# A third order of the list of steps in a macaron block (MoE FFN, linear attention, MoE FFN)

**Profiler page.** One profiled execution on the slowest core, in us unless ns is written; L12 is line 12 of the kernel. 1 busy time (PEld: TensorE's weight loads), 2 busy tenths in 40 slices (PEclk: granted clock), 3 DMA queues, 4 the chain that ended last, 5 costly groups with the idle time before them and its releaser, 6 DMA issues.

```text
span 520.4 us, 8106 instructions
## 1 busy us (share of the span) xinstructions
PE 427.4 (82%) x2599; PEld 338.1 (65%) x2599; DVE 363.8 (70%) x790; ACT 276.6 (53%) x560; POOL 172.7 (33%) x253
## 2 busy tenths in 40 slices
PE   6995997869989099698889988977699999987860
PEld 6773775769988076455665565555399899865740
DVE  5869785798777036949599575658777978457954
ACT  3664874637565037523954652461367665765730
POOL 3624783170000025425412082076210100178810
PEclk8997999988999679979999998979989999998875
DMA  6279632565768911010100010001376674233201
GB/s 185 72 223 251 179 109 100 203 233 200 257 213 312 364 42 41 6 25 11 32 1 0 1 43 0 0 26 48 135 258 243 218 233 172 75 89 98 79 17 40
DMA packets 50815, 62.92 MB, mean 121 GB/s; under 512 B 7771, under 2 KB 36820, under 8 KB 50774
## 3 DMA queue, kind: packets, MB, share of 16 engines
q1 hardware_dynamic: 45892, 53.07, 31.1%
q0 software_dynamic: 3072, 6.30, 4.2%
q10 hardware_dynamic: 1810, 3.04, 1.7%
HBM read 19.84 MB, written 19.43 MB: 75 GB/s over the span
## 4 chain that ended last, share of the span: by engine, by line
PE 32%; issue 21%; POOL 16%; DVE 16%; DMA 7%; ACT 4%; SPq 2%; ACTq 0%; POOLq 0%; DVEq 0%
POOL sorted L1587 9%; POOL g L1602 5%; PE psA L703 4%; PE psA L705 4%; PE psA L704 4%; PE psB L703 3%; PE psB L705 3%; PE psB L704 3%; PE psC L963 2%; DMA results<-yb 2%; PE psB L914 2%; DVE x L1431 2%; DMA sorted<-wvT 2%; DVE hh L1361 2%; DVE bst L1189 1%
## 5 line engine op out<-in xcount | busy, mean ns | idle before, releaser
L1364 DVE TENSOR_TENSOR hl<-hid,hh 128x1024 fp32r<-128x1024 f32 x70 | 86.0, 1233 | 12.0 <-ACT hh L1096 10.3
L1089 ACT ACTIVATE hid<-psA,cols 128x512 f32<-128x512 f32 (+1 forms) x128 | 65.9, 581 | 23.4 <-DVE hl L1364 13.4
L1587 POOL DMA_INDIRECT sorted<-tok,di x48 | 54.4, 1134 | 49.2 <-DVE di L1339 35.5
L703 PE MATMUL psB<-hh,W 128*128 128x512 f32 (+1 forms) x128 | 47.3, 370 | 9.0 <-DVE hl L1364 8.5
L1602 POOL DMA_INDIRECT g<-results,di x24 | 24.9, 1038 | 81.1 <-DMA results<-yb 73.8
L1567 POOL TENSOR_SCALAR ve<-mv 128x4 f32<-128x4 f32 x20 | 7.2, 359 | 131.4 <-DVE mv L1192 131.1
L1602 POOL DMA_INDIRECT g<-results,dy x24 | 30.7, 1279 | 53.5 <-DMA results<-yb 46.7
L704 PE MATMUL psB<-hl,W 128*128 128x512 f32 (+1 forms) x128 | 45.2, 353 | 0.0
L705 PE MATMUL psB<-hh,W 128*128 128x512 f32 (+1 forms) x128 | 45.0, 352 | 0.0
L1089 ACT ACTIVATE hid<-psA,cols_d 128x256 f32<-128x256 f32 x88 | 34.6, 479 | 15.3 <-PE psA L705 13.1
L703 PE MATMUL psB<-hh,Wd 128*128 128x256 f32 x88 | 26.8, 304 | 18.1 <-issue 15.1
(11 more groups left out here) (257 smaller groups left out, 1231.7 us busy)
## 6 DMA issues: line engine op xcount, KB each, us to landing
Wd<-W SPq DMA_DIRECT2D x44, 512.0 KB, 3.1
sorted<-tok SPq DMA_DIRECT2D x1, 7552.0 KB, 22.4
xb<-sorted SPq DMA_DIRECT2D x38, 128.0 KB, 2.6
results<-yb SPq DMA_DIRECT2D x38, 128.0 KB, 2.6
pb<-gate_table SPq DMA_DIRECT2D x16, 256.0 KB, 3.7
stage<-in_L_ffn_w_dram SPq DMA_DIRECT2D x14, 256.0 KB, 4.9
sorted<-wvT ACTq DMA_DIRECT2D x1, 2432.0 KB, 8.8
out_dram<-x SPq DMA_DIRECT2D x4, 256.0 KB, 2.3
```

The lines of the kernel that those rows point to most:

```text
L703: nc.tensor.matmul(o, ah, bh, start=start, stop=False)
L1089: last = nc.scalar.activation(hid[:, u % 2, q * width:(q + 1) * width], ps(st)[:, q * width:(q + 1) * width], ACT.Gelu, bias=bias)
L1364: nc.vector.tensor_tensor(hl[:, u % HS, :], hid[:, u % 2, :], hh[:, u % HS, :].bitcast(F32), ALU.subtract)\
L1587: nc.gpsimd.indirect_dma_start(xs[ix(r)], bass.IndirectOffsetOnAxis(di[:, ix(r), k, j:j + 1], 0), tok[:, j, :], None)\
```

**Old kernel.**

- time, median of 3 runs: 518.67 us (518.17 to 519.73)
- profiled execution: 522.21 us, span 520.4 us
- TensorE busy: 427.4 us, 82%
- VectorE busy: 363.8 us, 70%
- ScalarE busy: 276.6 us, 53%
- GpSimd busy: 172.7 us, 33%
- mean granted TensorE clock: 0.921

**Reference program.**

```python
x = x + 0.5 * ffn(layernorm(x))        # FFN1
x = x + attention(layernorm(x))
x = x + 0.5 * ffn(layernorm(x))        # FFN2

def ffn(x):
    logits = (x @ gate_w + gate_b) / 0.9
    keep = the two largest of 8 logits
    p = softmax(where(keep, logits, -inf))
    h = gelu(einsum('bsd,edf->bsef', x, w1) + b1)      # exact gelu
    out = einsum('bse,bsed->bsd', p, einsum('bsef,efd->bsed', h, w2) + b2)
    return layernorm(out) * ln_g + ln_b

def attention(x):                                      # 16 heads of 64
    q, k, v = x @ wq + bq, x @ wk + bk, x @ wv + bv
    qm, km = elu(q) + 1, elu(k) + 1
    kv = einsum('nshd,nshm->nhmd', km, v)
    z = 1 / (einsum('nlhd,nhd->nlh', qm, km.sum(1)) + 1e-6)
    return einsum('nlhm,hmf->nlf', einsum('nlhd,nhmd,nlh->nlhm', qm, kv, z), wo) + bo
```

**Change tried.** Only the list ORDER is replaced; no step is added or taken away. In it:

- `fill` (zeroing `tok` and filling `sorted2`) moves from between `yt.29` and `low.32`, the end of FFN1's sparse units, to behind `ksum.1`, in attention batch 1.
- At the start `W.0` stands behind `stats.f1.0` and `W0.0`, `bias.A` behind the first gate; `fill1`, `wv` and `wo` stand behind `up.4`, `W.5` and `down.4`; `exp.f1.1` stands ahead of the scatters, and `slots.f1.1` behind `mix.3`.
- The attention features (`K`, `Q`, `Kf`, `Qf`), the gathers, the dense units of FFN2 and the stores stand in other places.

```diff
 ORDER = """
-W.0 stats.f1.0 W0.0 bias.A norm.f1.0 stats.f1.1 W0.1 W.1 stats.f1.2 xl.f1.0 stats.f1.3 norm.f1.1 xT.f1.0.C heat.-1.0 heat.-1.1
...
-xl.f1.3 exp.f1.0 W.3 logits.f1.2 soft.f1.0 low.2 logits.f1.3 probsT.f1.D top.f1.1.0 pb.f1 top.f1.1.1 fill1 Wl.3 top.f1.1.2 up.4
-wv down.1 up.5 W.4 W.5 top.f1.1.3 low.3 mix.1 route.f1.1.D consts table.f1 slots.f1.1 scatter.f1.0 scatter.f1.1 scatter.f1.2
-scatter.f1.3 wo scatter.f1.4 scatter.f1.5 scatter.f1.6 scatter.f1.7 scatter.f1.8 exp.f1.1 scatter.f1.9 scatter.f1.10 low.4 Wl.4
-down.2 mix.3 low.5 up.6 down.3 up.7 wvT.0.C up.8 low.6 W.6 down.4 Wl.5 down.5 up.9 mix.5 scatter.f1.11 low.7 low.8 Wl.6 W.7
...
-low.30 low.31 down.29 up.32 xb.33 yt.28 down.30 xb.34 yt.29 fill low.32 gather.f1.1.0 shift.f1.2 yt.30 up.33 down.31 down.32
-low.33 up.34 yt.31 K.0.0 low.34 yt.32 down.33 down.34 yt.33 yt.34 K.0.1 Kf.0.0 gather.f1.1.1 Kf.0.1 Q.0.0 kv.0.0 Qf.0.0
...
+stats.f1.0 W0.0 W.0 norm.f1.0 stats.f1.1 W0.1 stats.f1.2 norm.f1.1 route_consts xT.f1.0.C W.1 xl.f1.0 W.2 heat.-1.0 stats.f1.3
+gate.f1.0.D heat.-1.1 bias.A norm.f1.2 up.0 xl.f1.1 logits.f1.0 xT.f1.1.C up.1 gate.f1.1.D top.f1.0.0 xl.f1.2 top.f1.0.1
...
+soft.f1.0 logits.f1.2 low.1 low.2 W.4 logits.f1.3 probsT.f1.D top.f1.1.0 down.0 top.f1.1.1 top.f1.1.2 pb.f1 top.f1.1.3 exp.f1.0
+up.4 fill1 exp.f1.1 consts scatter.f1.0 down.1 Wl.3 scatter.f1.1 low.3 W.5 wv route.f1.1.D up.5 up.6 scatter.f1.2 mix.1 table.f1
+scatter.f1.3 scatter.f1.4 low.4 Wl.4 scatter.f1.5 down.2 scatter.f1.6 scatter.f1.7 mix.3 down.3 slots.f1.1 scatter.f1.8
+scatter.f1.9 low.5 Wl.5 wvT.0.C up.7 up.8 down.4 wo W.6 down.5 scatter.f1.10 down.6 up.9 up.10 down.7 down.8 low.6 mix.5 low.7
...
+low.30 xb.32 down.29 low.31 xb.33 yt.28 yt.29 up.32 up.33 gather.f1.1.1 down.30 low.32 xb.34 yt.30 down.31 down.32 shift.f1.2
+low.33 low.34 up.34 yt.31 gather.f1.1.2 yt.32 K.0.0 down.33 down.34 yt.33 yt.34 K.0.1 Kf.0.0 kv.0.0 Kf.0.1 Q.0.0 K.0.2 kv.0.1
...
+gather.f1.3.3 norm.att.2 Q.1.3 kv.1.3 Kf.1.3 xT.att.2.A kvout.1 kt.1.2 ksum.1 fill top1.f1.3 Qf.1.0 Qf.1.1 Qf.1.2 kt.1.3 Qf.1.3
...
```

More of the change, by code:

```diff
@@ L65 @@
 ORDER = """
-W.0 stats.f1.0 W0.0 bias.A norm.f1.0 stats.f1.1 W0.1 W.1 stats.f1.2 xl.f1.0 stats.f1.3 norm.f1.1 xT.f1.0.C heat.-1.0 heat.-1.1
-up.0 xT.f1.1.C gate.f1.0.D route_consts W.2 Wl.1 up.1 xl.f1.1 xl.f1.2 logits.f1.0 gate.f1.1.D xT.f1.2.C norm.f1.2 top.f1.0.0
-norm.f1.3 up.2 xT.f1.3.C top.f1.0.1 up.3 gate.f1.2.D down.0 top.f1.0.2 low.0 Wl.2 top.f1.0.3 logits.f1.1 low.1 gate.f1.3.D
-xl.f1.3 exp.f1.0 W.3 logits.f1.2 soft.f1.0 low.2 logits.f1.3 probsT.f1.D top.f1.1.0 pb.f1 top.f1.1.1 fill1 Wl.3 top.f1.1.2 up.4
@@ L70 @@
-wv down.1 up.5 W.4 W.5 top.f1.1.3 low.3 mix.1 route.f1.1.D consts table.f1 slots.f1.1 scatter.f1.0 scatter.f1.1 scatter.f1.2
-scatter.f1.3 wo scatter.f1.4 scatter.f1.5 scatter.f1.6 scatter.f1.7 scatter.f1.8 exp.f1.1 scatter.f1.9 scatter.f1.10 low.4 Wl.4
-down.2 mix.3 low.5 up.6 down.3 up.7 wvT.0.C up.8 low.6 W.6 down.4 Wl.5 down.5 up.9 mix.5 scatter.f1.11 low.7 low.8 Wl.6 W.7
-down.6 down.7 mix.7 down.8 low.9 wvT.1.C prep up.10 low.10 low.11 VW.0.C picks down.9 up.11 up.12 VW.1.C down.10 W.8 mix.9
@@ L74 @@
[L74 to L77, removed]
@@ L78 @@
-yt.20 up.24 down.22 low.24 shift.f1.1 yt.21 xb.26 up.25 yt.22 down.23 low.25 xb.27 yt.23 up.26 down.24 xb.28 up.27 low.26
-down.25 yt.24 xb.29 low.27 yt.25 up.28 low.28 down.26 up.29 xb.30 down.27 yt.26 xb.31 up.30 xb.32 yt.27 low.29 up.31 down.28
-low.30 low.31 down.29 up.32 xb.33 yt.28 down.30 xb.34 yt.29 fill low.32 gather.f1.1.0 shift.f1.2 yt.30 up.33 down.31 down.32
-low.33 up.34 yt.31 K.0.0 low.34 yt.32 down.33 down.34 yt.33 yt.34 K.0.1 Kf.0.0 gather.f1.1.1 Kf.0.1 Q.0.0 kv.0.0 Qf.0.0
-gather.f1.1.2 K.0.2 Q.0.1 kv.0.1 kt.0.1 gather.f1.1.3 Kf.0.2 kv.0.2 kt.0.2 K.0.3 Q.0.2 Qf.0.1 Kf.0.3 kt.0.3 Q.0.3 shift.f1.3
@@ L83 @@
[L83 to L111, removed]
@@ L112 @@
-finish.f2.2 fstat.f2.3 finish.f2.3 down.69 accT.f2.C
+stats.f1.0 W0.0 W.0 norm.f1.0 stats.f1.1 W0.1 stats.f1.2 norm.f1.1 route_consts xT.f1.0.C W.1 xl.f1.0 W.2 heat.-1.0 stats.f1.3
+gate.f1.0.D heat.-1.1 bias.A norm.f1.2 up.0 xl.f1.1 logits.f1.0 xT.f1.1.C up.1 gate.f1.1.D top.f1.0.0 xl.f1.2 top.f1.0.1
+norm.f1.3 Wl.1 top.f1.0.2 Wl.2 xT.f1.2.C low.0 top.f1.0.3 up.2 logits.f1.1 xl.f1.3 W.3 gate.f1.2.D xT.f1.3.C up.3 gate.f1.3.D
+soft.f1.0 logits.f1.2 low.1 low.2 W.4 logits.f1.3 probsT.f1.D top.f1.1.0 down.0 top.f1.1.1 top.f1.1.2 pb.f1 top.f1.1.3 exp.f1.0
@@ new lines @@
+up.4 fill1 exp.f1.1 consts scatter.f1.0 down.1 Wl.3 scatter.f1.1 low.3 W.5 wv route.f1.1.D up.5 up.6 scatter.f1.2 mix.1 table.f1
+scatter.f1.3 scatter.f1.4 low.4 Wl.4 scatter.f1.5 down.2 scatter.f1.6 scatter.f1.7 mix.3 down.3 slots.f1.1 scatter.f1.8
+scatter.f1.9 low.5 Wl.5 wvT.0.C up.7 up.8 down.4 wo W.6 down.5 scatter.f1.10 down.6 up.9 up.10 down.7 down.8 low.6 mix.5 low.7
+wvT.1.C low.8 Wl.6 mix.7 low.9 up.11 scatter.f1.11 VW.0.C down.9 picks W.7 low.10 low.11 mix.9 down.10 VW.1.C up.12 down.11 prep
@@ new lines @@
+VW.2.C W.8 Wl.7 up.13 up.14 low.12 W.9 VW.3.C down.12 down.13 mix.11 up.15 Wl.8 low.13 bvwo.0.C mix.13 Wl.9 low.14 low.15
+down.14 xb.16 bvwo.1.C down.15 shift.f1.0 xb.17 up.16 mix.15 xb.18 fstat.f1.0 low.16 accT.f1.C up.17 xb.19 up.18 down.16 xb.20
+low.17 low.18 kbias up.19 xb.21 yt.16 low.19 down.17 finish.f1.0 up.20 xb.22 up.21 low.20 down.18 yt.17 stats.att.0 down.19
+xb.23 up.22 yt.18 low.21 xb.24 low.22 yt.19 up.23 gather.f1.1.0 down.20 down.21 norm.att.0 xb.25 yt.20 up.24 soft.f1.1 low.23
@@ new lines @@
+down.22 xT.att.0.C xl.att.0 yt.21 low.24 xb.26 down.23 up.25 xb.27 up.26 yt.22 yt.23 shift.f1.1 low.25 xb.28 down.24 down.25
+yt.24 up.27 low.26 xb.29 down.26 yt.25 low.27 low.28 up.28 xb.30 up.29 yt.26 down.27 low.29 down.28 yt.27 xb.31 up.30 up.31
+low.30 xb.32 down.29 low.31 xb.33 yt.28 yt.29 up.32 up.33 gather.f1.1.1 down.30 low.32 xb.34 yt.30 down.31 down.32 shift.f1.2
+low.33 low.34 up.34 yt.31 gather.f1.1.2 yt.32 K.0.0 down.33 down.34 yt.33 yt.34 K.0.1 Kf.0.0 kv.0.0 Kf.0.1 Q.0.0 K.0.2 kv.0.1
@@ new lines @@
+Q.0.1 K.0.3 kt.0.1 Q.0.2 gather.f1.1.3 Q.0.3 kv.0.2 Qf.0.0 Kf.0.2 kt.0.2 Qf.0.1 Kf.0.3 kt.0.3 gather.f1.2.0 Qf.0.2 Qf.0.3
+comb.f1.1 ksum.0 fstat.f1.1 kv.0.3 top1.f1.1 gather.f1.2.1 gs.0 finish.f1.1 den.0.0 stats.att.1 denz.0 kvout.0 den.0.1 G.0 z.0.0
+heat.0.1 z.0.1 heat.0.0 norm.att.1 xT.att.1.A z.0.2 gather.f1.2.2 out.0.0 z.0.3 K.1.0 gather.f1.2.3 shift.f1.3 qz.0.0
+gather.f1.3.0 qz.0.1 K.1.1 xl.att.1 out.0.1 out.0.2 top1.f1.2 K.1.2 gather.f1.3.1 K.1.3 qz.0.2 kv.1.0 kv.1.1 outc.0 out.0.3
+qz.0.3 Kf.1.0 Q.1.0 Q.1.1 comb.f1.2 Q.1.2 Kf.1.1 kt.1.1 fstat.f1.2 kv.1.2 Kf.1.2 finish.f1.2 gather.f1.3.2 stats.att.2
@@ new lines @@
+gather.f1.3.3 norm.att.2 Q.1.3 kv.1.3 Kf.1.3 xT.att.2.A kvout.1 kt.1.2 ksum.1 fill top1.f1.3 Qf.1.0 Qf.1.1 Qf.1.2 kt.1.3 Qf.1.3
+oT.0 den.1.0 xl.att.2 comb.f1.3 K.2.0 K.2.1 fstat.f1.3 den.1.1 K.2.2 att.0 K.2.3 kv.2.0 kv.2.1 finish.f1.3 Kf.2.0 stats.att.3
+Kf.2.1 kt.2.1 denz.1 gs.1 Kf.2.2 Kf.2.3 norm.att.3 G.1 Q.2.0 z.1.0 stats.f2.0 kv.2.2 xT.att.3.A exp.f2.0 Q.2.1 z.1.1 out.1.0
+z.1.2 qz.1.0 z.1.3 xl.att.3 out.1.1 norm.f2.0 Q.2.2 scatter.f2.0 kt.2.2 out.1.2 qz.1.1 qz.1.2 qz.1.3 xT.f2.0.A Qf.2.0 Q.2.3
@@ new lines @@
+gate.f2.0.A Qf.2.1 ksum.2 xl.f2.0 kv.2.3 Qf.2.2 scatter.f2.1 kt.2.3 logits.f2.0 top.f2.0.0 top.f2.0.1 outc.1 top.f2.0.2
+top.f2.0.3 gs.2 route.f2.0.A scatter.f2.2 out.1.3 K.3.0 den.2.0 slots.f2.0 Qf.2.3 Kf.3.0 att.1 soft.f2.0 den.2.1 oT.1 stats.f2.1
+kvout.2 G.2 K.3.1 norm.f2.1 K.3.2 kv.3.0 xT.f2.1.A denz.2 kv.3.1 Kf.3.1 z.2.0 kt.3.1 scatter.f2.3 Kf.3.2 K.3.3 qz.2.0 kt.3.2
+Kf.3.3 qz.2.1 kt.3.3 z.2.1 out.2.0 logits.f2.1 qz.2.2 top.f2.1.0 gate.f2.1.A z.2.2 out.2.1 z.2.3 Q.3.0 Q.3.1 out.2.2 out.2.3
@@ new lines @@
+qz.2.3 top.f2.1.1 outc.2 top.f2.1.2 top.f2.1.3 route.f2.1.A Qf.3.0 att.2 stats.f2.2 Qf.3.1 oT.2 slots.f2.1 Q.3.2 norm.f2.2
+scatter.f2.4 scatter.f2.5 xl.f2.1 Qf.3.2 Q.3.3 ksum.3 kv.3.2 xT.f2.2.A scatter.f2.6 kv.3.3 Qf.3.3 gate.f2.2.A shift.f2.0
+scatter.f2.7 logits.f2.2 den.3.0 top.f2.2.0 exp.f2.1 top.f2.2.1 top.f2.2.2 top.f2.2.3 scatter.f2.8 scatter.f2.9 heat.3.0
+route.f2.2.A slots.f2.2 gs.3 den.3.1 denz.3 G.3 qz.3.0 qz.3.1 kvout.3 qz.3.2 scatter.f2.10 heat.3.1 table.f2 xl.f2.2 soft.f2.1
+z.3.0 z.3.1 z.3.2 shift.f2.1 qz.3.3 z.3.3 out.3.0 out.3.1 out.3.2 xb.35 out.3.3 soft.f2.2 dest.f2 outc.3 up.35 xb.36 low.35
@@ new lines @@
+att.3 oT.3 xb.37 up.36 low.36 shift.f2.2 down.35 up.37 xb.38 low.37 down.36 yt.35 scatter.f2.11 xb.39 up.38 down.37 exp.f2.2
+stats.f2.3 yt.36 xb.40 up.39 yt.37 low.38 xb.41 up.40 low.39 xb.42 down.38 down.39 low.40 norm.f2.3 xb.43 up.41 low.41 yt.38
+xT.f2.3.C up.42 xl.f2.3 down.40 logits.f2.3 top.f2.3.0 top.f2.3.1 top.f2.3.2 shift.f2.3 xb.44 gate.f2.3.C top.f2.3.3 low.42
+yt.39 up.43 down.41 yt.40 xb.45 exp.f2.3 up.44 low.43 down.42 xb.46 up.45 yt.41 low.44 xb.47 yt.42 up.46 xb.48 down.43 down.44
@@ new lines @@
+yt.43 low.45 low.46 xb.49 up.47 low.47 yt.44 up.48 soft.f2.3 down.45 xb.50 down.46 low.48 up.49 xb.51 yt.45 probsT.f2.C low.49
```

(8 more changed lines are left out.)

**Effect.** New time over old: 0.9587, so faster.

The new order takes 500.11 us (median of ten runs, 495.29 to 505.07), against 520.21 us for the kernel before, measured again beside it (515.99 to 523.85). The ratio is 0.9587, with a 95% interval of 0.9536 to 0.9637: by the ratio about 21.5 us less (0.0413 x 520.21). The ratio leaves out executions in the slower of the chip's two states, such as three of the ten after, so the medians of all, 20.1 us apart, give a little less. The profiled execution took 503.65 us, 3.5 us more than the median, so its single times are read with that in mind.

The account below looks back on a forecast made before the run. Where the change acts, the kernel was taken as bound by one DMA filling `sorted2` with zeros, 22.4 us to land. Sum: 518.7 - 14.6 - 1 = 503 us, one more for the clock: 502 us, range 497 to 508.

Parts of the forecast that it names:

- The term of 14.6 us: End of FFN1: TensorE's 14.61 us wait ahead of `down.34` is on the path of everything that follows; 14.6 us gained.
- The term of 1 us for the clock: In the gap at the end of FFN1: the clock of 0.63 there may give one more us.
- The stores stood behind the fill in one queue: End of FFN1: small result stores behind the fill on its queue cannot land; ScalarE's copy to `yb` waits 14.18 us.
- The fill fits into attention: Attention, 236 to 330 us: DMA share is only 0.04, TensorE busy 84.59 of 94 us; the fill's bytes fit there.
- The feared loss: `norm.f2.0` on ScalarE waits for nearly all the fill: 14.6 us gained, 22.4 lost, about 526 us; chance of slower 0.03.
- about 6 us of slack: `kvout.1` to `norm.f2.0`: 29.4 us apart, fill needs 22.4 us and its memset under 1 us; about 6 us left.
- The start, forecast as about 1 us of gain: At the start: scatters begin at about the same time, `exp.f1.1` leaves their middle; 0 to 2 us, 1 us likely.

**Why the prediction was right.**

The forecast was 502 us: 518.7 us, less the 14.6 us that TensorE waited at the end of FFN1, less 1 us for the new start, less 1 us for the clock, with the fill hidden in attention.

**The main cause.** The zero fill of the second sorted buffer, 7.5 MB in one DMA, stood in SyncE's DMA queue ahead of the last result stores of FFN1. The first store behind it, issued at 160.33 us, took 22.0 us and landed with the fill, at about 182 us; with the fill moved away, the stores there took 1.8 us (median). The copy that reuses that store's buffer waited 14.18 us, TensorE 14.61 us with it, and every later step too. With the fill alone moved into attention, the old order went from 519.57 to 502.76 us (ratio 0.9688); with the fill alone put back, the new order went back to 518.52 us (0.9963 of the kernel before, an interval that holds 1). The same step acts in both directions, so this is shown.

**The term of 14.6 us.** It was forecast as wholly on the path of what follows, and it was: the move alone gave 16.2 us, with an interval of 12.7 to 19.7 us (from the ratio's interval, times 519.57).

**The term of 1 us for the clock.** It was too small. Before, the stretch behind the idle time ran at half speed (columns: stretch, length, busy us of TensorE, its weight loads, VectorE, ScalarE and GpSimd, granted clock, DMA share, GB/s):

```profile
183.00:189.00 6.00, 5.85 (x22) 5.00 (x23) 1.61 (x2) 0.74 (x2) 0.00 (x0) 0.51 0.24 67
```

With the fill moved alone, the stretch behind FFN1 ran at full speed:

```profile
172.00:200.00 28.00, 25.64 (x183) 18.05 (x181) 19.27 (x42) 18.19 (x38) 11.53 (x14) 1.00 0.13 34
```

The lower level is 1.2 GHz, the upper 2.4 GHz, and what went before the fall was 14.6 us of idleness. The Trainium skill, "TensorE: Matmul & The Clock Gate", section "What's actually happening", states the fall to the lower level after idleness; this trace agrees with it, at 0.51. What it cost is read from the same two TensorE instructions in both traces, the first of the step that had waited (`down.34`, in the last sparse units of FFN1) and one of the first of attention. Before, the first started at 182.93 us, after its wait of 14.61 us, and the second thus:

```profile
189.69 0.39 PE L703 MATMUL psA<-xh,Ah 128*128 128x512 f32 x1
```

With the fill moved alone:

```profile
169.03 0.36 PE L703 MATMUL psB<-hh,Wd 128*128 128x256 f32 x1 [0.31 <-issue]
...
173.40 0.39 PE L703 MATMUL psA<-xh,Ah 128*128 128x512 f32 x1
```

The work between them took 6.76 us before and 4.37 us after the move, 2.4 us less. The wait was 14.3 us shorter (14.61 against 0.31), and up to the wait this trace was 0.4 us later than the one before. So the second instruction came 16.3 us earlier (14.3 + 2.4 - 0.4), about as much as the whole kernel gained by the move.

**The stores stood behind the fill in one queue.** The prediction said so from the order of issue, without a test. Putting the same fill at the same place on ScalarE's queue gave 505.37 us (0.9747) with stores of 7.7 us (median) instead of up to 22.0, so leaving the queue brought 13.1 of the 16.2 us. The other 3 us or so are likely the price of the full DMA engines; the intervals of the two times overlap. The Trainium skill, "DMA: Bandwidth & Descriptors", section "Queues, rings and completion order", says that each DMA engine takes turns between the queues that it has work for. The 7.7 us agree with that. The same page's section "Rules for kernel authors" says that spreading DMAs over the issuing engines doesn't help bandwidth and only saves issue time. For bandwidth the traces agree (the fill took 24.9 us instead of 22.4), but for the wait of a small DMA behind a large one they don't: it fell by 14 us.

**The fill fits into attention.** The feared loss was `norm.f2.0`, FFN2's first normalisation, waiting for the fill on ScalarE, for up to 22.4 us; about 6 us of slack were forecast, counted from `kvout.1`, a step of ScalarE ahead of the fill in the list. The fill landed after 23.3 us, and `norm.f2.0` started about 12 us later without a wait. TensorE stayed busy for 22.87 of the 24 us of the fill. The slack was larger because the fill started before `kvout.1` had run (235.95 against 244.39 us): the fill waits for VectorE to zero `tok`, which VectorE did at 235.07 us, and not for ScalarE.

**The start, forecast as about 1 us of gain.** That term is not shown. With the start alone put back to the old order the kernel took 498.51 us, ratio 0.9601, and the new order has 0.9587, their intervals nearly the same. A loss of 4 to 9 us that a single trace of the new order suggested fell with the same run. That trace belonged to an execution 3.5 us above the median, and a kernel with the same start had its first sparse load 4.5 us earlier.

**How near the figure came.** That 502 us came within 2 us of 500.11 us is partly luck. It is the time that the fill's move alone gives (502.76 us), with 1 us for the start that is not shown and a clock term that was too small. And the kernel before took 520.21 us this time instead of 518.67 us: by the ratio, 518.67 us become about 497 us, the lower edge of the range forecast, 497 to 508 us.

**What stays open.** The forecast left out some 5 us of the gain by the ratio: 4.1% in all against 3.1% for the fill alone. The intervals of the two touch (0.9536 to 0.9637 and 0.9621 to 0.9755), and the rest of the new order with the fill put back gave a ratio of 0.9963, whose interval holds 1. So the rest of the new order may be worth about 1%, or nothing. If it is worth something, the traces point to attention: from the last copy to `yb` in FFN1 to `norm.f2.0` the three kernels with attention in the new order took 94.7 to 95.5 us, the three with the old one 97.7 to 100.1 us. These are single executions, the two lists do not have quite the same steps in that stretch, no run tested it, and which step it would be was not found.

**What to carry to other kernels.**

A large DMA that nobody waits for soon can still hold the later DMAs of its queue, as the fill held a store for 22.0 us here: before it is issued, look for small transfers behind it whose buffers are about to be reused. Move it to a stretch where the DMA engines are idle and the compute engines are busy, or at least to another queue than the small ones; here the first gave 16.2 us and the second 13.1 us. And compare a stage between two traces only by more than one trace of each: the same list of steps started its sparse stage at 84.8 and at 89.3 us.

**What the runs showed of the hardware that was not expected.**

With the DMA engines filled by another queue's 7.5 MB, a 128 KB store took 7.7 us (median) instead of 1.8 us, and two indirect gathers beside the fill in attention took 7.6 us (median) instead of about 2.6 us: sharing the engines cost a small transfer some 5 to 6 us here, standing in the same queue up to 20 us.

Behind the fill, SyncE was also held while it issued. Before, its instruction for the first store behind the fill took 9.50 us:

```profile
160.33 9.50 SPq L692 DMA_DIRECT2D results<-yb  x1
```

With the fill on ScalarE's queue the same instruction took at most 0.37 us (ns, min/median/max):

```profile
L687 SPq DMA_DIRECT2D results<-yb x7: 359/359/368, 154.3 to 175.6; - x7
```
